# Rolling the unrolled batch, chunk and unit loops of a two-layer gated cross-attention kernel into hardware loops

## The chip, the cores and the metric

One core of one Trainium2 chip runs the whole program. The metric is the device time of one execution in microseconds, as the median over the runs.

## The reference, cut to what matters

The input `x` is [4, 1024, 256] (4096 tokens). Two gated layers are added to it, one after the other:

```python
# layer 0: cross-attention to 64 context rows, 16 heads of 16, then 16 experts, 4 chosen per token
x = x + tanh(g_xattn[0]) * attention0(layernorm(x), ctx)
x = x + tanh(g_ffn[0])   * experts(layernorm(x))
# layer 1: attention over context and x (64 + 1024 keys), causal, then a quantised linear map
dots = einsum('bhid,bhjd->bhij', q, k) * d ** -0.5
dots = where(j_idx > i_idx + mem_len, -inf, dots)
x = x + tanh(g_xattn[1]) * (einsum('bhij,bhjd->bhid', softmax(dots), v) @ Wout + bout)
x = x + tanh(g_ffn[1])   * quantised_linear(layernorm(x))
```

## The kernel before, in words

The program is written engine by engine. Every stage is a block with one instruction list for each of TensorE (PE), VectorE (DVE), ScalarE (ACT), GpSimd (POOL) and SyncE (SP); the engines meet only through semaphores, and all five meet at the end of a block. A wait names a semaphore and a value. In a list written out by a Python loop this value is a constant; in a hardware loop (`Fori`) it is computed into a register from the loop's counter.

The stages, in order, with their semaphore prefix:

- `a` (lines 409 to 775), first cross-attention. 8 chunks of 512 tokens (4 batches, 2 halves each). `chunks` at L455 drives all engines but SP: for each chunk PE transposes and projects the next chunk's queries (L634, L642), makes scores (L651, L653), transposes the probabilities of this one (L661), multiplies with the values (L679) and the output weights (L689), while DVE does the softmax (L574, L576, L582).
- `e` (lines 777 to 1262), the experts. It is written out and the change does not touch it.
- `r` (lines 1263 to 1470), layer norm and the projections to q, k and v. 4 batches. DVE first adds four fetched expert rows to each token (`combine`, L1382 to L1393, 32 additions of a tile of 128x256 in a batch, L1391), normalises, and splits results into a high and a low half (L1405, L1414); ACT takes the high halves (L1358, L1365).
- `c` (lines 1568 to 1881), the causal attention. 16 units (4 batches, 4 groups of 4 heads). For a unit PE makes two kinds of scores: with queries as rows (S, L1766 for the mask and L1771), of which DVE takes the maxima (L1717) one unit ahead, and transposed (T, L1785), of which ACT takes the exponentials (L1696). POOL clears the keys above the diagonal (L1667) and PE multiplies with the values (PV, L1857). The order of T, PV and S on PE is a table written out by hand (`ORDER`), the same for each unit. T uses three banks of PSUM in turn, so a T product waits until ACT has read the bank three products back (`c_exp`); an exponential waits for its product (`c_t_full`) and the first one of a step also for the PV that still reads its buffer (`c_pv`); a PV on the diagonal waits for POOL (`c_diag`).
- `o` (lines 1883 to 2036), the output projection and the last layer norm: 8 chunks, `chunks` at L1899.
- `f` (lines 2038 to 2110), the quantised map: 8 chunks.

Which loops are hardware loops before: SP in `a`, `r`, `c` and `f`; POOL in `r`, `c` and `o`; DVE in `c` (L1749, 14 turns of one unit). Written out are: all other engines in `a`; ACT, DVE and PE in `r`; ACT and PE in `c`; ACT, DVE and PE in `o`; DVE and PE in `f`.

Two helpers matter. `hold` (L112) is a wait that stands as an instruction of its own if its value is in a register: then a semaphore `tick`, which nobody reads, is counted up with it. `units` (L1589) is a hardware loop of 5 turns with 3 units in each (the three buffers of `q`, `k` and values), and the last unit written out:

```python
def hold(eng, sem, n, tick):
    eng.wait_ge(sem, n)
    if not isinstance(n, int):
        eng.sem_inc(tick, 1)
...
def units(eng, body):
    with eng.Fori(0, TRIPLES) as i:
        for r in range(NBUF):
            body(i * NBUF + r, r, i)
    for u in range(TRIPLES * NBUF, UNITS):
        body(u, u % NBUF, u // NBUF)
```

The functions that the change touches follow.

## Time and profile before

| what | value |
|---|---|
| median of 3 runs | 1649.39 us (1635.34, 1649.39, 1651.86) |
| the profiled execution | 1635.34 us, its span 1633.6 us |
| PE, DVE, ACT, POOL busy in the span | 70%, 64%, 39%, 32% |
| mean granted TensorE clock | 0.844 of full speed |
| stages (us of the span) | `a` 28 to 240, `e` to 790, `r` 797 to 956, `c` 962 to 1520, `o` 1524 to 1588, `f` 1590 to 1633.6 |

The profiled execution is the fastest of the three and lies 14.05 us below their median. What surrounds the span is 1.7 us. A busy share of an engine counts neither register nor semaphore instructions nor branches.

### The profile page before, as it was taken

To read this page: it belongs to the slowest core of one execution; us is meant where nothing else is said; L and a number is where in the kernel's file an instruction comes from. 1 tells how busy PE (TensorE), PEld (TensorE's weight loads), DVE (VectorE), ACT (ScalarE), POOL (GpSimd) and SP (SyncE) were. 2 spreads that over 40 slices of the span, in tenths; PEclk is the share of its full clock that TensorE was granted. 3 is DMA by queue.
4 is the path that set the end of the run, shared out by engine and by line. 5 is a ranking of instruction groups with operands and counts; after the bars stand their busy time and mean duration, and the time that the engine had idled before them with its cause. 6 is when DMAs were issued, how large, how long until landed. Compare 5 with 4: busy or idle time off the path is not lost. (4 is left out here: it accounts for less than half of the span.)

```text
span 1633.6 us, 24610 instructions
## 1 busy us (share of the span) xinstructions
PE 1139.3 (70%) x8159; PEld 574.3 (35%) x8159; DVE 1038.6 (64%) x2003; ACT 636.3 (39%) x1273; POOL 529.0 (32%) x607
## 2 busy tenths in 40 slices
PE   3799973333226767767157656989998898898767
PEld 2455552121114434444024322333333333332556
DVE  4899966344414444444378727788887888882475
ACT  0455542112101111211113221677677677767440
POOL 1334324577625555655311142111111111121010
PEclk7999996566558789878568775899999999999998
DMA  6010101122367666673347661111211111110003
GB/s 194 20 40 20 39 1 55 62 97 86 141 189 171 123 144 150 145 145 71 135 180 253 209 181 36 36 36 38 69 36 37 53 53 36 41 31 2 0 1 103
DMA packets 190215, 141.18 MB, mean 86 GB/s; under 512 B 127369, under 2 KB 162956, under 8 KB 190107
## 3 DMA queue, kind: packets, MB, share of 16 engines
q1 hardware_dynamic: 164906, 81.49, 20.8%
q0 software_dynamic: 18848, 50.70, 8.8%
q10 hardware_dynamic: 6352, 7.54, 1.4%
q8 instruction: 68, 1.11, 0.3%
q14 instruction: 41, 0.33, 0.1%
HBM read 53.56 MB, written 69.01 MB: 75 GB/s over the span
## 5 line engine op out<-in xcount | busy, mean ns | idle before, releaser
L1717 DVE TENSOR_REDUCE small<-ps 128x2 f32<-128x960 f32 (+6 forms) x384 | 383.4, 1042 | 69.7 <-PE ps L1771 67.9
L1696 ACT ACTIVATE region<-ps 128x512 f32<-128x512 f32 (+5 forms) x768 | 343.3, 532 | 117.2 <-PE ps L1785 115.4
L1667 POOL TENSOR_SCALAR_AFFINE_SELECT region<-region 128x512 f32<-128x512 f32 (+2 forms) x160 | 87.7, 548 | 443.4 <-ACT region L1696 443.4
L868 POOL DMA_INDIRECT token_rows<-region,small x174 | 171.3, 984 | 158.4 <-DVE small L1083 108.0
L1785 PE MATMUL ps<-region 50*128 50x512 f16 (+5 forms) x896 | 192.5, 326 | 42.4 <-ACT region L1696 41.7
L1857 PE MATMUL ps<-region 128*32 128x512 f32 (+5 forms) x1792 | 187.3, 490 | 7.9 <-POOL region L1667 7.2
L1208 PE MATMUL ps<-region 128*128 128x384 f16 x696 | 149.5, 375 | 40.2 <-DMA region<-expert_rows 39.6
L1771 PE MATMUL ps<-region 48*128 48x480 f16 (+6 forms) x896 | 149.3, 337 | 5.0 <-DVE small L1717 4.5
L860 POOL DMA_INDIRECT expert_rows<-region,small x128 | 129.2, 1009 | 44.6 <-issue 37.5
L1219 PE MATMUL ps<-region 128*128 x522 | 81.2, 311 | 85.4 <-DVE region L1098 84.3
L914 ACT ACTIVATE region<-ps 128x384 f32<-128x384 f32 x58 | 28.5, 491 | 236.6 <-PE ps L1208 111.5
L1785 PEld LDWEIGHTS ps<-region 50*128 50x128 f16 (+1 forms) x896 | 54.4, 95 | 178.0 <-ACT region L1696 150.6
L1208 PEld LDWEIGHTS ps<-region 128*128 x696 | 75.8, 111 | 100.6 <-issue 68.5
L472 POOL TENSOR_TENSOR region<-region,small 128x1024 f32<-128x1024 f32 x32 | 61.0, 1917 | 118.0 <-DVE small L585 118.0
L1098 DVE COPY region<-ps 128x768 f32<-128x768 f32 x58 | 55.4, 955 | 63.3 <-remote 53.5
L1219 PEld LDWEIGHTS ps<-region 128*128 128x128 f16 x522 | 54.0, 109 | 113.4 <-issue 101.5
L1766 PE MATMUL ps<-small 64*128 64x128 bf16 (+1 forms) x768 | 74.5, 248 | 23.8 <-DMA region<-v_parts 18.7
L228 POOL TENSOR_TENSOR rstd<-ve,half 128x4 f32<-128x4 f32 x24 | 24.5, 1021 | 182.2 <-DVE ve L218 174.7
L1771 PEld LDWEIGHTS ps<-region 48*128 48x128 f16 x896 | 52.4, 97 | 62.6 <-DVE small L1717 32.9
L1456 PE MATMUL ps<-region 128*128 128x512 f16 (+1 forms) x240 | 58.8, 416 | 17.0 <-DVE region L1414 11.3
L1088 DVE SCALAR_TENSOR_TENSOR region<-ps,region 128x384 f32<-128x384 f32 x58 | 32.1, 554 | 57.6 <-ACT region L914 36.4
L653 PE MATMUL ps<-region,small 128*128 128x512 f32 x128 | 65.4, 592 | 0.0
(243 smaller groups left out, 1682.2 us busy)
## 6 DMA issues: line engine op xcount, KB each, us to landing
region<-token_rows POOLq DMA_DIRECT2D x16, 1024.0 KB, 7.7
v_parts<-region SPq DMA_DIRECT2D x16, 576.0 KB, 5.8
region<-v_parts SPq DMA_DIRECT2D x16, 576.0 KB, 4.2
region<-k_parts SPq DMA_DIRECT2D x96, 68.0 KB, 2.2
region<-q_parts SPq DMA_DIRECT2D x96, 64.0 KB, 2.1
k_parts<-region SPq DMA_DIRECT2D x16, 272.0 KB, 3.5
x_sb<-in_x ACTq DMA_DIRECT2D x8, 512.0 KB, 9.0
region<-in_w13T SPq DMA_DIRECT2D x16, 256.0 KB, 3.1
```

Source lines behind the costliest of these rows:

```text
L653: ins = nc.tensor.matmul(o, qT[:, m, j * P:(j + 1) * P], kbd[:, m, bass.ds(b, 1), :].rearrange("p a n -> p (a n)"), start=False, stop=True)
L860: nc.gpsimd.indirect_dma_start(out=xs, out_offset=bass.IndirectOffsetOnAxis(ap=sloti[:, b, at_:at_ + 1], axis=0), in_=rows[:, b, j, :], in ...
L868: nc.gpsimd.indirect_dma_start(out=ys, out_offset=bass.IndirectOffsetOnAxis(ap=home[:, g % HOMES, j:j + 1], axis=0), in_=y_out[:, b, j, :] ...
L1208: ins = nc.tensor.matmul(ps[:, 2 + 2 * (g % 2) + half_, 0:GROUP], w, xgT[:, g % G_BUFS, part, kh, :], start=n == 0, stop=n == 5)
L1219: ins = nc.tensor.matmul(ps[:, 6 + j // 2, (j % 2) * D:(j % 2 + 1) * D], (hgh, hgl)[part][:, g % 2, j * P:(j + 1) * P], flat((w2h, w2l)[lo ...
L1667: nc.gpsimd.affine_select(out=t, in_=t, compare_op=ALU.is_ge, fill=0.0, base=r0, pattern=[[0, G], [1, w]], channel_multiplier=-1).then_inc ...
L1696: nc.scalar.activation(dst, src, ACT.Exp, scale=SCALE).then_inc(s_exp, 1)
L1717: nc.vector.tensor_reduce(nmp[:, qt, :, p0:p0 + np_, place], s_pair(n + first)[:, :, 0:np_ * nk] .rearrange("p e (h k) -> p e h k", h=np_) ...
L1766: nc.tensor.matmul(o, mask_id[rows[half], part, :], mask_dg[rows[half], part, 0:np_, :], start=part == 0, stop=False, skip_group_check=True)
L1771: ins = nc.tensor.matmul(banks[half][:, p * nk:(p + 1) * nk], qa[r, v, p0 + p, qt * P:(qt + 1) * P], ka[r, v, p0 + p, k0:k0 + nk], start=n ...
L1785: ins = nc.tensor.matmul(o, ka[rr, tbuf, pair, kt * P:kt * P + rows], qa[rr, tbuf, pair, q0:q0 + nq], start=True, stop=True)
L1857: ins = nc.tensor.matmul(ps[32 * h:32 * h + 32, O_BANK, q0 - hf * CH:q0 - hf * CH + nq], vg[0:rows, buf, (kt * G + h) * 32:(kt * G + h + 1 ...
```

## The change: what it does

Nine loops that Python wrote out become hardware loops, each for the engines named below. No matrix product, no vector operation and no transfer is added, removed or put in another order.

```diff
@@ hold
     eng.wait_ge(sem, n)
-    if not isinstance(n, int):
-        eng.sem_inc(tick, 1)
+    eng.sem_inc(tick, 1)
@@ stage a, chunks: POOL, ACT, DVE, PE (3 turns of two chunks)
-                for b in range(B - 1):
+                with eng.Fori(0, B - 1) as b:
                     for h in range(2):
                         body(b * 2 + h, h, b, b + h, True)
@@ stage r, ACT (4 turns)
-                for b in range(B):
+                with act.Fori(0, B) as b:
@@ stage r, DVE (3 turns), PE (4 turns)
-                for b in range(B - 1):
+                with dve.Fori(0, B - 1) as b:
                     batch(b, True)
...
-                for b in range(B):
+                with eng.Fori(0, B) as b:
@@ stage c, ACT (5 turns of three units)
-                for u in range(UNITS):
-                    body(u, u % NBUF, u // NBUF)
+                units(act, body)
@@ stage c, PE (4 turns of three units, then two units written out)
-                for u in range(UNITS - 2):
+                with pe.Fori(0, TRIPLES - 1) as i:
+                    for r in range(NBUF):
+                        u = i * NBUF + r
+                        run(plan, u * N_RING + N_FIRST, u, r, i)
+                for u in range((TRIPLES - 1) * NBUF, UNITS - 2):
                     run(plan, u * N_RING + N_FIRST, u, u % NBUF, u // NBUF)
@@ stage o, chunks: ACT, DVE, PE (3 turns of two chunks)
-                for b in range(B - 1):
+                with eng.Fori(0, B - 1) as b:
@@ stage f, DVE (3 turns), PE (4 turns)
-                for b in range(B - 1):
+                with dve.Fori(0, B - 1) as b:
...
-                for b in range(B):
+                with pe.Fori(0, B) as b:
```

The lines of the changed file lie one lower before stage `c` and two lower in it. What is new in the instruction lists is register arithmetic (REGISTER_ALU, and ISA, which is several such operations in one) ahead of what waits for a value or uses an address that moves with the counter. Semaphore instructions that only wait are not listed by themselves; a wait is named at the next row.

PE in stage `c`, one piece of the middle of a unit, before. L1785 is a T product, L1766 and L1771 are S, L1857 is PV:

```order
L1785 MATMUL ps<-region 128x448 [waits c_exp] x2
L1857 MATMUL ps<-region 32x320 [waits c_diag]
L1857 MATMUL ps<-region 32x320 x3
L1771 MATMUL ps<-region 128x416 [waits c_s_read]
L1771 MATMUL ps<-region 128x416
L1785 MATMUL ps<-region 128x512 [waits c_exp] x2
```

The same piece in the changed kernel (L1783 is T, L1769 is S, L1855 is PV, L117 is in `hold`):

```order
L1834 REGISTER_ALU
L1783 MATMUL ps<-region 128x448 [waits c_exp]
L1834 REGISTER_ALU
L1783 MATMUL ps<-region 128x448 [waits c_exp]
L117 REGISTER_ALU
L1855 MATMUL ps<-region 32x320 [waits c_diag]
L1855 MATMUL ps<-region 32x320 x3
L1759 REGISTER_ALU
L1769 MATMUL ps<-region 128x416 [waits c_s_read]
L1769 MATMUL ps<-region 128x416
L1834 REGISTER_ALU
L1783 MATMUL ps<-region 128x512 [waits c_exp]
```

Each product that waits has a register addition ahead of it, and between the two T products of a pair one stands too. The wait for `c_diag`, which the first PV product carried, is now a semaphore instruction of its own (by `hold`) ahead of it.

ACT in stage `c`, one step of four exponentials and the first of the next, before:

```order
L1696 ACTIVATE region<-ps 128x448 [waits c_t_full,c_pv]
L1696 ACTIVATE region<-ps 128x448 [waits c_t_full] x3
L1696 ACTIVATE region<-ps 128x512 [waits c_t_full,c_pv]
```

and in the changed kernel:

```order
L1686 REGISTER_ALU
L1688 REGISTER_ALU [waits c_pv]
L1695 ACTIVATE region<-ps 128x448 [waits c_t_full]
L1688 REGISTER_ALU
L1695 ACTIVATE region<-ps 128x448 [waits c_t_full]
L1688 REGISTER_ALU
L1695 ACTIVATE region<-ps 128x448 [waits c_t_full]
```

Where the first exponential of a step had a semaphore instruction ahead of it for one of its two waits, the wait for `c_pv` is now carried by a register addition, and the exponential itself waits for its product.

DVE in stage `r`, the additions of `combine`, in the changed kernel; before they stood as a run of eight with nothing between them:

```order
L117 REGISTER_ALU
L1390 ISA [waits r_combined]
L1390 SCALAR_TENSOR_TENSOR x_sb<-region,weights,x_sb 128x256
L117 REGISTER_ALU
L1390 ISA [waits r_combined]
L1390 SCALAR_TENSOR_TENSOR x_sb<-region,weights,x_sb 128x256
```

Each addition now has a register addition, a semaphore instruction that waits for the addition two before it, and one for its address.

## Rows read from the trace of the kernel before

**Rows 1.** The page's first part: span, and busy time of each engine.

```profile
span 1633.6 us, 24610 instructions
PE 1139.3 (70%) x8159; PEld 574.3 (35%) x8159; DVE 1038.6 (64%) x2003; ACT 636.3 (39%) x1273; POOL 529.0 (32%) x607
```

**Rows 2.** Busy time by stretch: the stages that the change touches.

```profile
62.00:240.00 178.00, 163.98 (x778) 99.10 (x777) 151.98 (x238) 99.19 (x166) 60.82 (x39) 0.98 0.09 27
...
797.00:956.00 159.00, 97.25 (x520) 54.28 (x520) 113.29 (x292) 42.85 (x82) 24.51 (x36) 0.74 0.65 211
962.00:1520.00 558.00, 476.77 (x4605) 169.22 (x4606) 419.92 (x481) 360.96 (x803) 111.38 (x180) 0.94 0.16 44
1524.00:1588.00 64.00, 50.22 (x251) 39.72 (x248) 47.03 (x133) 26.99 (x39) 8.55 (x9) 0.93 0.00 1
1590.00:1633.60 43.60, 30.11 (x128) 25.77 (x128) 21.92 (x29) 0.00 (x0) 0.38 (x1) 0.85 0.29 97
```

**Rows 3.** Waits, 12 units of stage `c` (1060 to 1439 us).

```profile
engine line waited for: us in total, times, longest us
PEld ps L1785 <- ACT region L1696: 107.1, 167, 1.1
ACT region L1696 <- PE ps L1785: 85.7, 120, 1.4
DVE small L1717 <- PE ps L1771: 37.0, 102, 0.6
...
PEld ps L1857 <- POOL region L1667: 15.5, 48, 0.4
```

**Rows 4.** Timeline of one step of stage `c`.

```profile
1178.28 0.69 DVE L1741 TENSOR_TENSOR region<-ps,small 128x512 f32 x1
...
1180.21 0.64 POOL L1667 TENSOR_SCALAR_AFFINE_SELECT region<-region 128x512 f32<-128x512 f32 x1 [1.28 <-ACT region L1696]
...
1180.90 0.16 PEld L1857 LDWEIGHTS ps<-region 128*32 128x32 f32 x8 [0.38 <-POOL region L1667]
...
1181.56 0.35 PE L1785 MATMUL ps<-region 50*128 50x448 f16 x2
...
1182.01 1.85 ACT L1696 ACTIVATE region<-ps 128x448 f32<-128x448 f32 x4 [0.63 <-PE ps L1785]
...
1182.89 0.74 PE L1857 MATMUL ps<-region 128*32 128x320 f32 x8
```

**Rows 5.** Timeline, stage `e`: a product behind a semaphore and a register instruction.

```profile
602.20 0.96 DVE L1098 COPY region<-ps 128x768 f32<-128x768 f32 x1
...
603.41 0.88 PEld L1219 LDWEIGHTS ps<-region 128*128 128x128 f16 x9 [1.00 <-issue]
```

**Rows 6.** Timeline of DVE around the end of its hardware loop's turn.

```profile
1209.36 0.36 DVE L1739 RECIPROCAL small<-ps 128x32 f32<-128x32 f32 x1
1209.86 0.69 DVE L1741 TENSOR_TENSOR region<-ps,small 128x512 f32 x1
1210.92 1.23 DVE L1717 TENSOR_REDUCE small<-ps 128x2 f32<-128x1024 f32 x1 [0.37 <-PE ps L1771]
```

**Rows 7.** DMA queues that load instructions, 1060 to 1439 us: packets, MB, share of 16 engines.

```profile
q8 instruction: 27, 0.44, 0.5%
q14 instruction: 7, 0.06, 0.0%
```

**Rows 8.** The page's third and sixth part: the same queue over the span, and a short transfer.

```profile
q8 instruction: 68, 1.11, 0.3%
...
region<-q_parts SPq DMA_DIRECT2D x96, 64.0 KB, 2.1
```

**Rows 9.** Timeline of DVE, stage `r`.

```profile
856.04 6.41 DVE L1391 SCALAR_TENSOR_TENSOR x_sb<-region,weights,x_sb 128x256 f32<-128x256 f32 x16
862.49 1.41 DVE L211 BATCH_NORM_STATS2 stats<-x_sb 128x6 f32<-128x256 f32 x4
```

**Rows 10.** Timeline of DVE, stage `o`: one chunk.

```profile
1554.96 0.38 DVE L215 BATCH_NORM_AGGREGATE mv<-stats 128x2 f32<-128x6 f32 x4
1555.38 0.17 DVE L218 TENSOR_SCALAR ve<-mv 128x4 f32<-128x4 f32 x1
1556.68 1.38 DVE L223 TENSOR_SCALAR xn<-x_sb,mv,rstd 128x256 f32<-128x256 f32 x4 [1.13 <-POOL rstd L228]
1557.97 1.21 DVE L1962 TENSOR_REDUCE small<-region 128x1 f32<-128x1024 f32 x1
1559.10 1.40 DVE L1956 SCALAR_TENSOR_TENSOR x_sb<-ps,tg,x_sb 128x512 f32<-128x512 f32 x2
1560.54 1.41 DVE L211 BATCH_NORM_STATS2 stats<-x_sb 128x6 f32<-128x256 f32 x4
1561.97 0.38 DVE L215 BATCH_NORM_AGGREGATE mv<-stats 128x2 f32<-128x6 f32 x4
```

## The prediction

> **What bounds the kernel now.** I read the page's busy shares first: no engine is busy all the time [rows 1], so the end is set stage by stage. The busy times by stretch come next [rows 2]. Stage `a` is PE's (164.0 of 178 us), with DVE close behind (152.0). In `r` DVE has 113.3 of 159 us, and PE only 97.3. Stage `c` is a third of the time: PE 476.8 of 558 us, DVE 419.9, ACT 361.0. In `o` PE has 50.2 and DVE 47.0 of 64 us, in `f` PE 30.1 of 43.6. Stage `e`, the longest, isn't touched.
>
> In `c` the waits say how the engines pass the work [rows 3]: over 12 units PE's weight loads for T wait 107.1 us for ACT, and ACT waits 85.7 us for those products. Neither is the bound alone; the ring of T, exponential, mask and PV is, and what matters is each delay in it. One step shows the ring [rows 4]: POOL masks until 1180.85, PE's PV begins at 1180.90, the pair of T products behind it at 1181.56, ends at 1181.91, and ACT begins at 1182.01. A unit takes 31.6 us, from DVE's multiplication at 1178.28 to the same one at 1209.86 [rows 4, 6].
>
> **What the change adds on the instruction lists.** In the changed PE loop of `c`, three units have 255 register additions, 15 fused register instructions and 36 semaphore instructions; before, a unit had 10 semaphore instructions and no register arithmetic. So PE goes from 10 to 102 such instructions a unit. ACT gets 184 additions and 6 fused ones for three units, and loses its 14 semaphore instructions a unit. DVE in `r` gets 50 fused, 48 additions and 32 semaphore instructions a batch. These counts are the program's, not the trace's.
>
> **What one of them costs.** No row shows it directly, so I bound it by neighbours. Where a PE product waits with nothing ahead of it, it starts 0.05 us after its releaser (1180.85 to 1180.90) [rows 4]. In stage `e` a product stands behind a semaphore and a fused register instruction: DVE's copy ends at 603.16 and the product starts at 603.41, 0.25 us later [rows 5]. The difference of 0.20 us for two is 0.10 us each, the upper end. The lower end is nothing, since arithmetic that stands ahead of a wait can be done while the engine still works. DVE's loop shows both: the multiplication at L1741, behind a fused instruction that carries the wait, starts 0.14 us after the reciprocal's end (1209.72 to 1209.86), and the turn of the loop right after it is covered, since the next maximum is put down to PE [rows 6]. So an addition in the shadow of work costs nothing, one between a release and the work that it releases costs up to 0.10 us.
>
> **Stage c, each step.** Of the 10 PV on the diagonal in a unit, the wait now stands in a semaphore instruction ahead. It matters where PE is really waiting for POOL: 48 times in 12 units [rows 3], 4 a unit, so 4 x 0.10 = 0.4 us. Between the two T products of a pair stands an addition. Behind a PV (0.74 us long, [rows 4]) PE has work queued and the addition is hidden; where it isn't, the second product starts 0.10 us late and I give this 0.3 us a unit, three or so such pairs. Against it ACT gains: now its first exponential starts 0.10 us after the product's end (1181.91 to 1182.01) [rows 4], with a semaphore instruction between; without it, by the 0.05 us of a plain wait, it could start 0.05 us earlier. There are 14 first exponentials in a unit, of which I count half, 7 x 0.05 = 0.35 us. Net 0.35 us a unit; over the 12 units that PE loops, 4 us. Ends: ACT gains in full and PE loses nothing, -0.7 us a unit or -8 us; every one of PE's 92 new instructions exposed, 9.2 us a unit or +110 us. The value is near the low end because PE's waits are for ACT and POOL [rows 3], and behind each of them stand products of 0.35 to 0.74 us [rows 4] in whose shadow the next additions fall.
>
> **Loading instructions.** Here a rule speaks against the change. The two queues that load instructions move 27 packets of 16 KB and 7 of 8 KB in the 379 us of 12 units [rows 7], which is PE's and ACT's straight code; DVE, POOL and SP loop in that time and load nothing. So a loop that is short stays on the core. The longest of those has 119 instructions. At 64 bytes each (27 packets of 16 KB are 6,900 of that size; PE has 12 x 558 = 6,700 in that time, 274 products and their weight loads a unit and 10 waits) the new bodies are 1,950 instructions or 122 KB for PE in `c` and 342 or 21 KB for ACT. No row shows the turn of a loop of such a length. The Trainium skill, "Runtime: NRT & Kernel Launch", section "Instruction fetch mechanics", says that a taken branch to code outside the two blocks held makes the engine wait for a DMA. By that rule each turn of the long bodies stalls; without it none does. I price a stall from rows: a packet of 16 KB takes 1.1 us of one engine (0.3% of 16 engines and 1633.6 us over 68) [rows 8], and a short transfer takes 2.1 us from issue to landing [rows 8]. So 1 to 3 us, and I take 2.5. PE turns 3 times and ACT 4 times in `c`: 7 x 2.5 = 17.5 us, of which both engines' stalls fall partly together, since they are in the same unit: I take 10 us, and 0 to 21 as the ends.
>
> **Stages a, r, o, f.** In `a` PE is the bound and its products are long; some four additions a chunk stand behind a release from DVE (one for each of the four scores): 4 x 0.10 x 6 chunks = 2.4 us. In `r` DVE's additions go at 6.41 / 16 = 0.40 us each [rows 9]. Each now waits for the one two before it, then takes a semaphore and a fused instruction: 0.25 us at the price of [rows 5], less than the 0.40 us of the one between, so the pace should hold. What is exposed is at the ends: behind each of two combines, twice in each layer norm, and at the four fetched pieces, some 10 x 0.10 = 1 us a batch, 3 us in all. In `o` DVE's chain is a chunk's bound (7.0 us from 1554.96 to 1561.97, of which only 1.13 is idle) [rows 10]; three exposed places a chunk, 6 chunks: 1.8 us. In `f` 4 turns of short work, 0.5 us. The jumps back of the short loops, 27 in all, cost DVE's nothing now [rows 6]; I allow 2 us for the places where an engine has no work queued.
>
> **Sum.** 2.4 + 3 + 4 + 10 + 1.8 + 0.5 + 2 = 24 us over the profiled execution's 1635.34 us: 1659 us. That execution is the lowest of three and 14 us below the median; the median of the changed kernel should lie as far above its own best, so I forecast 1649.4 + 24 = 1673 us, 1.5% slower. Its own range is 1655 to 1695.
>
> **The rivals.**
> 1. Everything is hidden, loading too: only 2 to 6 us come, 1653 us. For it: DVE's loop in `c` with an addition for nearly each operation shows no idle time but PE's [rows 6], and the loops of today load nothing [rows 7]. Against it: 102 instructions a unit on the engine that the ring goes through.
> 2. PE's instruction list becomes the bound in `c`. If a third of the 110 us above is exposed, 1649 + 37 + 20 = 1706 us; in full 1780. For it: [rows 5]. Against it: rows of PV and S of 0.35 to 0.74 us between the waits. It decides once the queue ahead of PE is empty at most waits.
> 3. The core holds so little that each body longer than two blocks or across their edges is loaded again. Then the bodies of `a` and `r` (PE's some 550 instructions, DVE's 137 and 203) also load at each turn: 9 more stalls, 16 in all at the upper price of 3 us, 48 us, of which overlaps take 8, plus the 14 us of small costs: 1703 us. For it: the packets are no larger than 8 or 16 KB [rows 7]. Against it: a loop of 119 instructions, nearly a block of 128, most likely lies across an edge and still loads nothing. The Trainium skill's section named above has it so for code outside two blocks.
> 4. Faster. The place is ACT's first exponential of each step: the semaphore instruction ahead of it is gone, 14 x 0.05 x 15 units = 10.5 us, in a ring in which ACT waits 85.7 us in 12 units for T [rows 3]. If PE's additions all fall in the shadow of PV and long bodies stay on the core, the rest costs nothing: 1639 us. It decides where product to exponential is on the ring at every step, and needs the first term above to be zero.
>
> **How the numbers follow.** Forecast 48%, rival 1 22%, rival 2 13%, rival 3 9%, rival 4 8%. About 1% is what the runs here tell from no change (the three before differ by 1.0%), 1633 and 1666 us. The forecast lies for three quarters above 1666, with rivals 2 and 3 that gives slower 0.58; faster is half of rival 4, 0.05; within 1% the rest, 0.37. The range of 1644 to 1712 leaves out rival 4's better half and most of rival 2.
>
> **What would show it.** In the changed profile: a turn of a unit in `c` of 31.9 to 32.2 us for PE inside a loop, and each third turn 2 to 4 us longer, with a packet on the PE queue right at it; ACT's first exponential of a step 0.05 us after the product's end; DVE's additions in `r` still 0.40 us apart; `a` about 2 us longer, `r` 3, `o` 2, `e` the same. It would be wrong if the third turn is as long as the others (no reload, then 1660 or so), if additions in `r` go at over 0.5 us (then 96 of them alone cost 10 us), if PE's idle time put down to "issue" in `c` grows by tens of us (rival 2), or if units get shorter (rival 4).

## The result, and the profile after

The changed kernel takes 1692.5 us (median of four, 1691.1 to 1701.1) against 1649.3 us: ratio 1.0295, 95% interval 1.0236 to 1.0355. It is slower by 43 us; the forecast said 24. The profiled execution takes 1701.0 us.

The page's first part and the two queues that load instructions in the window of [rows 7] (packets, MB, share of 16 engines; q8 is PE's, q14 the other engines'):

```profile
span 1699.4 us, 27938 instructions
PE 1163.4 (68%) x8147; PEld 587.5 (35%) x8159; DVE 1039.1 (61%) x2003; ACT 640.8 (38%) x1277; POOL 526.6 (31%) x607
...
q8 instruction: 36, 0.59, 0.7%
q14 instruction: 17, 0.14, 0.2%
```

ACT has four instructions more than in [rows 1], and the queue that ACT's code comes by (q14) brings 17 packets where there were 7 [rows 7]. Busy times by stretch, with the columns of [rows 2] (`a`, `r`, all of `c`):

```profile
62.00:240.00 178.00, 161.54 (x759) 96.88 (x770) 152.90 (x237) 98.92 (x166) 61.18 (x39) 0.98 0.09 27
797.00:980.00 183.00, 102.65 (x558) 57.50 (x559) 119.09 (x303) 44.85 (x86) 36.22 (x48) 0.74 0.56 183
980.50:1581.80 601.30, 492.87 (x4600) 176.72 (x4600) 419.10 (x481) 365.16 (x808) 110.95 (x180) 0.89 0.16 44
```

All engines do the same work in `c` as before; the stage takes 601 us where it took 562, and the mean granted clock is 0.89 for 0.94. From where ACT leaves one stage to where it leaves the next, the stages took (us, before and after): `a` 213.0, 214.8; `e` 542.8, 563.4; `r` 176.6, 178.5; `c` 562.5, 601.3; `o` 68.8, 72.0; `f` and the end 43.8, 43.3 (what lies between `o` and `f`, 2.3 us in both, is left out). Without `e`, whose code is the same, that is 45.2 us, about the difference of the medians.

The unit is read at the same multiplication of DVE as in [rows 6], here L1739:

```profile
1101.71 0.69 DVE L1739 TENSOR_TENSOR region<-ps,small 128x512 f32 x1
1138.17 0.69 DVE L1739 TENSOR_TENSOR region<-ps,small 128x512 f32 x1
1175.70 0.69 DVE L1739 TENSOR_TENSOR region<-ps,small 128x512 f32 x1
1207.05 0.69 DVE L1739 TENSOR_TENSOR region<-ps,small 128x512 f32 x1
1243.44 0.69 DVE L1739 TENSOR_TENSOR region<-ps,small 128x512 f32 x1
```

The undisturbed unit is shorter than before: 31.35 us (1175.70 to 1207.05) for 31.65 (two units took 63.29 in the profile before). But of three units one takes 36.4 us, in which ACT's list jumps back, and one 37.5, in which PE's does. ACT and then PE at their jumps:

```profile
1124.61 2.06 ACT L1695 ACTIVATE region<-ps 128x512 f32<-128x512 f32 x4 [0.49 <-PE ps L1783]
1128.62 0.60 ACT L1677 ACTIVATE small<-ps 128x512 f32<-128x512 f32 x1 [1.94 <-PE ps L1855]
1131.53 1.28 ACT L1695 ACT_TABLE_LOAD   x1 [2.32 <-issue]
1132.83 2.06 ACT L1695 ACTIVATE region<-ps 128x512 f32<-128x512 f32 x4
```

```profile
1133.48 0.60 PE L1783 MATMUL ps<-region 50*128 50x512 f16 x1 [4.20 <-ACT region L1695]
...
1135.59 1.96 PE L1817 MATMUL ps<-ident,small 128*128 128x128 f32 x8 [0.43 <-DVE small L1715]
1139.60 0.29 PE L1783 MATMUL ps<-region 50*128 50x64 f16 x4 [2.05 <-issue]
1142.70 1.94 PE L1855 MATMUL ps<-region 128*32 128x512 f32 x8 [2.82 <-issue]
```

ACT ends at 1129.22, waits 2.32 us for nothing that the profile shows ("issue"), and then loads the table of the exponential, 1.28 us: a load stands in the loop, once a turn (the four more instructions). Meanwhile PE waits 4.20 us for ACT. PE's own jump, whose branch takes 3.6 us from 1135.7 in the record, shows as 2.05 us of "issue" behind the transpositions at L1817, and four products later it waits 2.82 us more. In each of the two waits one packet of 16 KB comes on PE's queue, at 1136.8 and at 1140.3. What PE's clock does meanwhile (the third column from the end):

```profile
1122.00:1130.00 8.00, 7.06 (x75) 2.45 (x71) 6.79 (x8) 4.62 (x9) 0.41 (x1) 1.00 0.03 9
1130.00:1134.00 4.00, 0.52 (x5) 0.46 (x7) 0.49 (x1) 2.46 (x4) 0.00 (x0) 0.84 0.39 109
1134.00:1142.00 8.00, 3.40 (x22) 2.32 (x19) 2.87 (x4) 1.34 (x4) 0.83 (x2) 0.50 0.43 121
1142.00:1146.00 4.00, 3.30 (x24) 0.81 (x25) 0.46 (x1) 0.87 (x2) 0.00 (x0) 0.50 0.00 0
1146.00:1154.00 8.00, 7.67 (x82) 2.61 (x79) 7.15 (x8) 6.19 (x15) 2.31 (x4) 0.98 0.01 2
```

PE was busy 0.52 of 4 us while it waited for ACT, and then the granted clock is 0.50 (1.2 of 2.4 GHz) from 1134 to 1146. So the eight PV that begin at 1142.70 take 1.94 us, where eight of the same size took 1.06 at 1125.89.

One step of the ring and the additions of `r`, against [rows 4] and [rows 9]:

```profile
1210.35 0.35 PE L1783 MATMUL ps<-region 50*128 50x448 f16 x2
1210.74 1.85 ACT L1695 ACTIVATE region<-ps 128x448 f32<-128x448 f32 x4 [0.66 <-PE ps L1783]
...
877.95 6.63 DVE L1390 SCALAR_TENSOR_TENSOR x_sb<-region,weights,x_sb 128x256 f32 x16
```

ACT starts 0.04 us behind the product (1210.70 to 1210.74) where it was 0.10. Additions in `r` go at 0.41 us each for 0.40.

### The profile page after: what moved, and what is told of

It reads as the page before. It is cut to its first block and busy times, and to the rows that moved or that the text cites. A ratio compares the mean times of both kernels' runs of the same rounds, so it can differ in the third digit from the quotient of the medians.

```text
span 1699.4 us, 27938 instructions
## 1 busy us (share of the span) xinstructions
PE 1163.4 (68%) x8147; PEld 587.5 (35%) x8159; DVE 1039.1 (61%) x2003; ACT 640.8 (38%) x1277; POOL 526.6 (31%) x607
## 5 line engine op out<-in xcount | busy, mean ns | idle before, releaser
L1783 PE MATMUL ps<-region 50*128 50x512 f16 (+5 forms) x896 | 193.0, 333 | 53.8 <-ACT region L1695 46.5
L1855 PE MATMUL ps<-region 128*32 128x512 f32 (+5 forms) x1792 | 195.5, 510 | 18.2 <-POOL region L1666 9.0
L1769 PE MATMUL ps<-region 48*128 48x480 f16 (+6 forms) x896 | 147.4, 341 | 5.2 <-DVE small L1715 4.5
L1783 PEld LDWEIGHTS ps<-region 50*128 50x128 f16 (+1 forms) x896 | 54.1, 96 | 196.4 <-ACT region L1695 150.3
L1207 PEld LDWEIGHTS ps<-region 128*128 x696 | 77.6, 113 | 94.3 <-issue 62.8
L1769 PEld LDWEIGHTS ps<-region 48*128 48x128 f16 x896 | 51.6, 99 | 62.5 <-DVE small L1715 42.6
L652 PE MATMUL ps<-region,small 128*128 (+1 forms) x128 | 65.4, 592 | 1.9 <-ACT small L510 0.9
```

What stands on the lines that cost most here:

```text
L652: ins = nc.tensor.matmul(o, qT[:, m, j * P:(j + 1) * P], kbd[:, m, bass.ds(b, 1), :].rearrange("p a n -> p (a n)"), start=False, stop=True)
L1207: ins = nc.tensor.matmul(ps[:, 2 + 2 * (g % 2) + half_, 0:GROUP], w, xgT[:, g % G_BUFS, part, kh, :], start=n == 0, stop=n == 5)
L1769: ins = nc.tensor.matmul(banks[half][:, p * nk:(p + 1) * nk], qa[r, v, p0 + p, qt * P:(qt + 1) * P], ka[r, v, p0 + p, k0:k0 + nk], start=n ...
L1783: ins = nc.tensor.matmul(o, ka[rr, tbuf, pair, kt * P:kt * P + rows], qa[rr, tbuf, pair, q0:q0 + nq], start=True, stop=True)
L1855: ins = nc.tensor.matmul(ps[32 * h:32 * h + 32, O_BANK, q0 - hf * CH:q0 - hf * CH + nq], vg[0:rows, buf, (kt * G + h) * 32:(kt * G + h + 1 ...
```

## The experiments

The theory after this reading: the jumps of the two long bodies make up the 39 us of `c` (ACT 5 us in its unit and some in the next, PE 6 or more), the undisturbed unit has gained, and `a`, `r` and `o` are 7 us longer. Each median is compared only with that of the kernel before on the same chip, since the kernel before ran at 1646 to 1672 us on different ones; so the table has ratios. "Stage c" is the time between the ends of `r` and `c` in one profile, the units are distances of DVE's multiplication as above.

| kernel | ratio, 95% | stage c | unit undisturbed | with ACT's jump | with PE's jump |
|---|---|---|---|---|---|
| before | 1 | 562.5 | 31.65 | | |
| before_again | | 581.9 | 31.6 to 32.6 | | |
| changed | 1.0295 (1.0236 to 1.0355) | 601.3 | 31.35 | 36.0 to 36.5 | 37.5 to 39.3 |
| after_again | 1.0293 (1.0212 to 1.0373) | 607.3 | 31.35 | 36.3 to 36.7 | 38.8 to 39.3 |
| act_list | 1.0180 (1.0123 to 1.0238) | 601.6 | 31.82 | | 41.2 to 43.3 |
| pe_list | 1.0136 (1.0064 to 1.0209) | 579.6 | 31.27 | 36.1 to 36.4 | |
| c_list | 1.0053 (1.0016 to 1.0089) | 569.2 | 31.75 | | |
| c_only | 1.0204 (1.0136 to 1.0273) | 603.4 | 31.34 | 36.3 to 36.7 | 37.5 to 38.7 |
| swap | 0.9889 (0.9844 to 0.9934) | 558.8 | 31.09 | | |
| act_turns | 0.9864 (0.9819 to 0.9909) | 550.3 | 31.09 | | |
| preload | 1.0213 (1.0157 to 1.0269) | 599.8 | 31.35 | 34.5 to 35.4 | 38.2 to 40.6 |
| a_only | 0.9985 (0.9951 to 1.0019) | 566.7 | 31.58 | | |
| mixed | 0.9955 (0.9920 to 0.9991) | 552.9 | 31.28 | | |
| one_unit | 1.0109 (1.0038 to 1.0180) | 576.7 | 31.35 | | 38.7 to 39.8 |
| pad56 | 1.0312 (1.0228 to 1.0395) | 608.4 | 31.35 | 36.1 to 36.6 | 40.1 to 42.0 |
| pad120 | 1.0259 (1.0163 to 1.0356) | 606.1 | 31.35 | 36.0 to 36.5 | 37.7 to 39.0 |
| pad44 | 1.0179 (1.0107 to 1.0252) | 591.7 | 31.35 | 32.9 to 34.2 | 38.3 to 40.1 |
| pad44_pe | 1.0029 (0.9983 to 1.0074) | 575.8 | 31.28 | 33.0 to 33.9 | |

### Which loop: act_list, pe_list, c_list, c_only

In each one or both of these edits is undone (in c_only the edits of `c` alone are made in the kernel before):

```diff
-                units(act, body)
+                for u in range(UNITS):
+                    body(u, u % NBUF, u // NBUF)
...
-                with pe.Fori(0, TRIPLES - 1) as i:
-                    for r in range(NBUF):
-                        u = i * NBUF + r
-                        run(plan, u * N_RING + N_FIRST, u, r, i)
-                for u in range((TRIPLES - 1) * NBUF, UNITS - 2):
+                for u in range(UNITS - 2):
                     run(plan, u * N_RING + N_FIRST, u, u % NBUF, u // NBUF)
```

> The changed kernel with ScalarE's part of stage c written out again (PE stays a loop). My theory, the jump back of the long ACT body: each of its 4 jumps costs about 2.6 us until the next instruction, 1.3 us for an ACT_TABLE_LOAD that stands in the loop, and what follows from both, 5 us in all, 4 x 5 = 20 us. Expected 1692.5 - 20 = 1672 us, long DVE turns only at PE's jumps (3 in place of 7). Rival one, register and semaphore instructions on the lists cost a steady bit in each unit: then ACT's list gives back little, within 4 us of the changed kernel, and the long turns stay. Rival two, only one engine's stalls matter (they overlap): then nothing changes while PE's jumps remain, 1692 us.

> The changed kernel with TensorE's part of stage c written out again (ACT stays a loop). My theory: each of PE's 3 jumps costs 6.2 us, 3 x 6.2 = 19 us: 1674 us. Rival one, the 92 extra register and semaphore instructions of PE in a unit cost a steady bit: then the units between the jumps (31.34 us in the changed kernel) get shorter by as much as they cost, and the gain is over 19 us. If these cost nothing, the undisturbed units stay at 31.3 us.

> The changed kernel with both of stage c's long loops written out again; the loops of a, r, o and f stay. My theory: the whole 39 us of stage c go and 7 us of a, r and o stay: 1649 + 7 = 1656 us, 1.004 of the kernel before. Rival, that the small loops, or stage e behind them, cost more than the stages' own spans show: over 1665 us.

> The kernel before with only PE's and ACT's loops of stage c made hardware loops. My theory: it has stage c's 39 us and nothing else: 1649 + 39 = 1688 us; its stage e is as long as before. Rival, that the 20 us by which stage e is longer in the changed kernel's profile are due to the other loops: then c_only and the kernel before have a short e in every profile, and the changed kernel and its other variants a long one.

c_list comes as expected: without the two long loops 0.53% is left, some 9 us. c_only gives 34 us (expected 39). pe_list comes near its number too, and its undisturbed units are hardly shorter than the changed kernel's (31.27 for 31.35): PE's loop with its registers costs 0.1 us a unit. act_list misses in stage `c`: 601.6 us, as with ACT's loop. Two things took the place of ACT's jumps: the undisturbed unit is 0.47 us longer with ACT's list, and each jump of PE, now alone, costs 10.4 us over it:

```profile
1100.07 0.69 DVE L1740 TENSOR_TENSOR region<-ps,small 128x512 f32 x1
1131.89 0.69 DVE L1740 TENSOR_TENSOR region<-ps,small 128x512 f32 x1
1173.99 0.69 DVE L1740 TENSOR_TENSOR region<-ps,small 128x512 f32 x1
```

In the changed kernel the two jumps lie one behind the other and hide each other in part: three units took 105.3 us there, 11.3 over three undisturbed ones, where alone they cost 10.4 (PE) and 6.0 (ACT, 5.0 and 1.0 in the next unit, means of four).

### Why the undisturbed unit is shorter: swap

```diff
-                        if n == 0 or t_list[n - 1][0] != k:
-                            act.wait_ge(s_pv, u * len(steps) + k + 1)
                         for half in range(2):
                             act.wait_ge(s_tfull, u * N_T + 2 * n + half + 1)
+                            if half == 0 and (n == 0 or t_list[n - 1][0] != k):
+                                act.wait_ge(s_pv, u * len(steps) + k + 1)
```

> The kernel before, all loops written out, with one change: ACT's two waits ahead of the first exponential of a step stand in the other order, so that the semaphore instruction ahead of it waits for the PV (c_pv) and the exponential itself for its product (c_t_full), as in the changed kernel. In the runs so far an undisturbed unit of stage c takes 31.75 us with ACT's list and 31.27 us with ACT's loop. If that order of waits is why, units here take 31.3 us, 0.35 less than the 31.65 of the kernel before, and 16 of them 6 us: about 1642 us, ratio 0.996. If the gain comes from the register form itself, units stay at 31.65 us and the time does not move.

Units take 31.09 us, 0.56 less than before: the order of the two waits is the cause of nearly all of it. A unit of the kernel before takes 31.57 and 31.71 in turn; in a_only, with the same code in `c`, all take 31.57, so 0.07 us hangs on something else. Against 31.57 the order is worth 0.48 us, and so it is between c_list and pe_list (31.75, 31.27) and between act_list and the changed kernel (31.82, 31.35), which differ by ACT's list. The table load at the start of `c` in this kernel, and the step of [rows 4]:

```profile
962.61 1.28 ACT L1696 ACT_TABLE_LOAD   x1
...
1139.06 0.69 DVE L1741 TENSOR_TENSOR region<-ps,small 128x512 f32 x1
...
1170.15 0.69 DVE L1741 TENSOR_TENSOR region<-ps,small 128x512 f32 x1
...
1173.37 0.35 PE L1785 MATMUL ps<-region 50*128 50x448 f16 x2
1173.76 1.85 ACT L1696 ACTIVATE region<-ps 128x448 f32<-128x448 f32 x4 [0.57 <-PE ps L1785]
```

The exponential starts 0.04 us behind its product (before 0.10), 3.61 us behind the multiplication (before 3.73). And the table load, at 962.61 here, stood behind the wait for the first product in the kernel before, whose rows are:

```profile
1010.00 1.28 ACT L1696 ACT_TABLE_LOAD   x1 [47.33 <-PE ps L1785]
1011.30 2.52 ACT L1696 ACTIVATE region<-ps 128x512 f32<-128x512 f32 x6
```

The ratio, 0.989 or 14 us, is more than the 6 us expected: the 13 units behind the first multiplication give 7, and what lies ahead of it, the first units with the table load, 5.8. How much of that is the table load, no run separates.

### Short bodies and the table: act_turns, preload, one_unit, mixed

```diff
-                for u in range(UNITS):
-                    body(u, u % NBUF, u // NBUF)
+                with act.Fori(0, UNITS) as u:
+                    body(u, None, None)
...
-                credit(nc.scalar.activation(junk[:, 1:2], half[:, 0:1], ACT.Copy), s_exp, T_FREE)
+                credit(nc.scalar.activation(junk[:, 1:2], half[:, 0:1], ACT.Exp), s_exp, T_FREE)
```

act_turns has both edits in the kernel before; preload the second alone in the changed kernel; one_unit both in the changed kernel; mixed is one_unit with PE's list written out.

> The kernel before, in which only ACT's part of stage c is a hardware loop, of 16 turns of one unit (115 instructions a body in place of 342), with the table of the exponential loaded ahead of the loop. My theory: a body of this length stays on the core and no table is loaded in it, so no turn is longer than another, and the units take 31.3 us: stage c 562 - 6 = 556 us, the whole about 1642 us. Rival, any ACT turn in this ring costs microseconds (with a body of 342 instructions it was 5 to 6 us): 16 x 5 = 80 us more, 1725 us. Rival between them, only the register instructions at a turn cost, 0.3 us each: 1647 us.

> The changed kernel, with one junk activation ahead of ACT's loop of stage c that makes the table of the exponential be loaded there, once, and no longer in each turn. My theory: of the 5 to 6 us of each of ACT's four jumps the table load of 1.28 us is a part that adds: 4 x 1.3 to 4 x 1.8 = 5 to 7 us less in stage c (601 to 595 us), the whole 1686 us. Rival: the table load falls where ACT would wait for PE anyway; then stage c stays at 601 us. Rival: the table load is what makes up the whole jump; then 4 x 5 = 20 us less.

> The changed kernel with PE's long loop kept in stage c and only ACT's loop short (one unit a turn, table ahead). act_list showed that without ACT's jumps each of PE's four long turns grows to 41 to 43 us, so that ACT's list gave nothing back in stage c (601.6 us). My theory, the stalls of the two engines hide each other: stage c is act_list's 601.6 us less ACT's faster form, 16 x 0.5 = 8, and 4 at the start of the stage: 590 us, three long turns of 41 to 43 us. Rival, the stalls add: stage c loses ACT's 5 us four times, 601 - 20 = 581 us, and the long turns stay at 37 to 39 us.

> The changed kernel with the two long bodies of stage c taken out: PE's list written out again, ACT's loop with one unit a turn and the exponential's table loaded ahead of it; a, r, o and f stay loops. My theory: costs and gains add. Stage c as in act_turns, 550 to 557 us, with units of 31.1 to 31.3 us and no long turn; a, r and o together 6 to 8 us longer: 1627 + 7 = 1634 to 1638 us, 0.993 of the kernel before, so faster than it. Rival: loops cost together more than each alone: 1645 us or more.

A hardware loop of 16 turns in the ring costs nothing if its body is short; the turns are all alike:

```profile
1111.25 0.69 DVE L1741 TENSOR_TENSOR region<-ps,small 128x512 f32 x1
1142.34 0.69 DVE L1741 TENSOR_TENSOR region<-ps,small 128x512 f32 x1
1173.44 0.69 DVE L1741 TENSOR_TENSOR region<-ps,small 128x512 f32 x1
```

act_turns is 1.4% faster than the kernel before (19 us, where 7 were expected) and the fastest of all, though its interval overlaps with swap's. preload takes 1.4 us out of ACT's unit (34.9 in the mean for 36.3), the table load; in stage `c` that hardly shows (599.8): PE's three jumps are 2.8 us longer together in this profile, and its start and its end, which varies (below), 1.5. one_unit gives stage `c` 24.6 us back, the rival's 20 rather than my 11: PE's jumps cost 7.3 to 8.4 us there and not act_list's 10.4. The units account for 18 of the 24.6; the other 6.4 lie in the end of the stage, which varies. Why the same PE list pays less beside ACT's short loop isn't settled. mixed, where seven of the nine loops are kept as they are and ACT's is cut to one unit, is 0.45% faster than the kernel before (0.1 to 0.8); I had expected 0.7%.

### Stage e: a_only, before_again, after_again

```diff
@@ stage a, chunks
-                for b in range(B - 1):
+                with eng.Fori(0, B - 1) as b:
```

> The kernel before, with only the loops of stage a made hardware loops. In the profiles so far stage e takes 542 to 546 us in the kernels whose stage a is written out (before, c_only, swap, act_turns) and 541 to 563 us in the five whose stage a is a loop. My theory: stage a itself is 1 to 2 us longer and stage e only varies from run to run, so the median is 1 to 3 us over before's, ratio 1.001. Rival: the loops of stage a leave something behind (the transfers of stage e start otherwise) that makes stage e 9 us longer on average: ratio 1.006, and e over 548 us in this profile.

> The kernel before as it is, for a second profile on the same chip. Its first profile was the fastest of its runs, with the granted clock at 1.00 in the last 50 us of stage c where the other kernels' profiles had 0.71 to 0.90. Expected: units of 31.65 us as before, a, r, o as before within 1 us, and, if the last 50 us of stage c vary from run to run, 57 to 62 us from the last turn of DVE's loop to the stage's end in place of 55.6.

> The changed kernel as it is, on the same chip as the others of this call and with a second profile. Expected: stage c 601 us within 3, a, r and o 2, 2 to 4 and 3 us over before's, ratio 1.030 to the kernel before within its interval, and a stage e that differs from the first profile's 563 us by as much as it does between kernels that share its code.

a_only is not slower, though `e` takes 570.7 us in its profile; on its chip all three profiles have 571 to 576 us, on that of before_again and after_again 565 and 573. And preload, where all loops of the change stand, has the shortest `e` of all, 540.6 us. So `e` goes by chip and execution. The 20 us of the first two profiles aren't the change's. The ratio repeats (1.0293), though after_again's stages `c` and `r` are longer than I expected (607.3 us for 601; `r` 5.1 over before_again's for 2 to 4). But stage `c` of before_again is 581.9 us, with the same program as the 562.5:

```profile
1200.00:1430.00 230.00, 206.78 (x2065) 75.77 (x2062) 188.60 (x217) 160.20 (x359) 39.03 (x72) 0.99 0.16 47
1440.00:1490.00 50.00, 44.96 (x429) 15.69 (x428) 39.55 (x48) 34.57 (x76) 7.62 (x14) 0.97 0.10 30
1510.00:1560.00 50.00, 44.18 (x244) 9.08 (x236) 3.77 (x8) 29.46 (x65) 5.87 (x11) 0.64 0.00 1
```

In the stage's last 50 us the granted clock is 0.64, where the first profile had 1.00; from DVE's last turn to the stage's end it takes 66.4 us for 55.6 (57 to 62 expected), and some units take 32.4 for 31.65, with the clock at 0.50 for 3.4 us across their ends. This is one execution, 14 us above its kernel's median on that chip; but swap, whose PE code is the same, has 0.66 in its last 50 us as well and takes 65 us, act_turns on the same chip 57. All kernels lie between 55.6 and 66.4 in that last stretch, so the 7 us that the first two profiles differ by there (62.8 for 55.6) can't be put down to the change.

### What makes a jump long: turns, places

Neither computes anything of the reference but the copy of the input to the output; ACT and PE run loops of small independent instructions.

```diff
+            for m, n in enumerate(ACT_BODIES):
+                with act.Fori(0, TURNS) as i:
+                    act.wait_ge(s_a, i + (m * TURNS + 1))
+                    for k in range(n):
+                        ins = nc.scalar.activation(dst[:, k:k + 1], src[:, 0:1], ACT.Copy)
+                    ins.then_inc(s_a, 1)
```

> No part of the computation is done: the input is copied to the output. Beside that, ACT runs loops of four turns with bodies of 100, 200, 260, 340, 420, 520 and 800 small activations, and TensorE loops with bodies of 240, 480, 560, 680, 800, 1000, 1400 and 2000 instructions (weight loads and products of 4 columns). Each turn waits for the one before. Read from it: the time between the branch and the next instruction. By the two kernels the bodies of 91, 119, 203, 292 and 473 instructions came back in 0.15 to 0.33 us and those of 342 (ACT) and 2035 (PE) in 2.6 and 3.6 us. Theory one, each engine holds a fixed number of instructions: one length on ACT between 203 and 342, one on PE between 473 and 2035, under which every jump is 0.3 us and over which every one is 2 to 4 us. Theory two, what counts is where the body lies in blocks of 256 instructions (16 KB): then the boundary is blurred, and jumps of one body all cost the same, but a shorter body can cost more than a longer one.

> No part of the computation is done: the input is copied to the output. ACT runs eight loops of the same body of 343 instructions one behind the other, and four of 263; PE six loops of 1500 to 2000 instructions. In turns, ACT's body of 343 came back at once (a turn of 31.87 us) while one of 263 waited 2.5 and 1.6 us at each jump, and its queue fetches 8 KB each 128 instructions; PE's fetches 16 KB each 256, and no turn up to 1403 instructions fetched anything, one of 2003 waited 4.2 and 1.3 us. Theory one, it counts in how many blocks of 128 the body lies: the eight equal bodies, whose starts shift by some 90 instructions, differ, some turn in 31.9 us and some in 34 us or more, all turns of one loop alike. Theory two, something else was with the body of 263 (its place behind the shorter loops): then all eight are alike. For PE I expect the bound between 1503 and 2003, at 7 blocks, 1792 instructions, by theory one.

turns, ACT (a run on one row is a loop that never waits): the body of 260 activations waits twice at each of three jumps; the next loop, of 340, doesn't:

```profile
142.11 0.57 ACT L175 ACTIVATE dst<-src 128x1 f32<-128x1 f32 x5 [2.35 <-issue]
144.08 23.91 ACT L175 ACTIVATE dst<-src 128x1 f32<-128x1 f32 x255 [1.40 <-issue]
...
198.69 0.57 ACT L175 ACTIVATE dst<-src 128x1 f32<-128x1 f32 x5 [2.46 <-issue]
200.67 99.46 ACT L175 ACTIVATE dst<-src 128x1 f32<-128x1 f32 x1060 [1.41 <-issue]
```

places, ACT: eight loops of the same 340 activations. The second and the fifth turn without a wait (in the rows of 2040, which hold the last turn of one loop, four of the next and the first of the one after), the first waits once, the third twice:

```profile
35.58 31.84 ACT L175 ACTIVATE dst<-src 128x1 f32<-128x1 f32 x340 [1.49 <-issue]
68.88 31.84 ACT L175 ACTIVATE dst<-src 128x1 f32<-128x1 f32 x340 [1.46 <-issue]
102.37 191.21 ACT L175 ACTIVATE dst<-src 128x1 f32<-128x1 f32 x2040 [1.65 <-issue]
295.15 0.95 ACT L175 ACTIVATE dst<-src 128x1 f32<-128x1 f32 x9 [1.57 <-issue]
297.26 31.00 ACT L175 ACTIVATE dst<-src 128x1 f32<-128x1 f32 x331 [1.16 <-issue]
...
498.02 191.21 ACT L175 ACTIVATE dst<-src 128x1 f32<-128x1 f32 x2040 [1.67 <-issue]
```

So equal bodies differ by where they lie, theory one. ACT's packets (8 KB) come every 128 instructions. In the first turn of the two loops that never wait they come twice (at instruction 94 and 225, 86 and 214 of 343), so their bodies meet two edges of blocks and lie in three; in that of the six others they come three times. These fetch again at each jump, which costs 1.4 to 1.8 us, or 2.8 to 3.3 where the first packet of the body comes right at its start (15, 17). The loops of turns fit once the edges are counted instead of the packets: in that of 263 they come at 16 and 130, and the next edge, 128 further, is still in the body; in that of 343 they come at 119 and 247, the edge before and the edge behind lie outside (a packet at 10 belongs to the one before).

On PE (16 KB every 256 instructions) no body up to 1603 instructions waits at a jump; those of 1703 and 1803 wait at one of three jumps, 4.4 and 3.9 us, those of 1903 and 2003 at each, and that of 2003 twice, 3.8 to 4.2 and 1.1 to 1.7 us. Here I had expected the bound at 1792, so it lies lower; and that one loop waits at one of its jumps and not at the others fits neither theory. Its cause is open.

### The same in the kernel: pad56, pad120, pad44, pad44_pe

The same lines in the changed kernel, with 56, 120 or 44 idle activations (pad44_pe has PE's list written out as well):

```diff
+                for n in range(44):
+                    nc.scalar.activation(filler[:, n:n + 1], half[:, 0:1], ACT.Copy)
                 credit(nc.scalar.activation(junk[:, 1:2], half[:, 0:1], ACT.Copy), s_exp, T_FREE)
```

> The changed kernel with 56 idle activations (one element of each partition) put ahead of ACT's loop of stage c, where ACT waits for some 45 us anyway. They move the loop's body by 56 instructions and change nothing in it. In places, the same body of 343 instructions turned at once or stalled by where it lay: its queue's fetches came at instruction 53, 93, 5, 45, 85, 125, 37 and 77 of a body (modulo 128), and the two loops with 85 and 93 never stalled. In the changed kernel the fetches come at 16 of ACT's body (144 and 272); with 56 more ahead they should come at 88. My theory: then ACT's loop is held and its jumps cost only the table load of 1.3 us each; stage c shrinks from 601 to about 582 us (576.7 of one_unit and 4 tables), the DVE turns that took 36.4 us take 32.6, and the kernel is 19 us faster than after_again. Rival, that ACT's jumps cost 5 us for another reason (register set-up, the semaphores at the turn): the turns stay at 36.4 us.

> The control to pad56: 120 idle activations ahead of ACT's loop, which put the fetches at 24 of the body, among the places that stall. My theory: everything as in after_again, turns of 36.4 us at ACT's jumps, stage c 601 us, same median within 3 us. If the padding itself does something (the clock, the start of the stage), it shows here as well.

> As pad56, with 44 idle activations. In pad56 the queue's fetches came at 86, 214 and 340 of a body of 342 instructions: the last block was touched by its last two instructions, so the body still lay in four blocks and stalled as before. With 44 the fetches come at 98 and 226, the next would be at 354, behind the body's end: it lies in three blocks. My theory (three blocks of 128 are held): no fetch in a turn, DVE's turns at ACT's jumps go from 36.3 to about 32.6 us (the table load stays), and the long turns at PE's jumps stay. Rival: position is not the cause in this kernel; 36.3 us as in pad56, pad120 and after_again.

> pad44 with PE's list written out again, so that only ACT's jumps are left. In pe_list each of the four costs 5.0 us in its turn and 1.0 in the next. My theory: without the fetch about 1.5 us of them are left, the table load: turns of 31.3, 32.6 and 31.4 us in place of 31.3, 36.3 and 32.3. Rival as for pad44: nothing changes against pe_list.

pad120 is as the changed kernel, as said (its median lies 8 us below after_again's, where 3 was expected; the intervals overlap). pad56 missed: nothing is gained, and its trace says why: a third packet still comes at instruction 340 of 342. pad44, which differs from it by 12 idle instructions, turns without fetching; ACT at its jump:

```profile
1104.72 2.06 ACT L1698 ACTIVATE region<-ps 128x512 f32<-128x512 f32 x4 [0.49 <-PE ps L1786]
1108.72 0.60 ACT L1680 ACTIVATE small<-ps 128x512 f32<-128x512 f32 x1 [1.94 <-PE ps L1858]
1109.34 1.28 ACT L1698 ACT_TABLE_LOAD   x1
1110.63 2.07 ACT L1698 ACTIVATE region<-ps 128x512 f32<-128x512 f32 x4
...
1184.41 0.69 DVE L1742 TENSOR_TENSOR region<-ps,small 128x512 f32 x1
1217.51 0.69 DVE L1742 TENSOR_TENSOR region<-ps,small 128x512 f32 x1
```

The 2.32 us of "issue" are gone, the table load stays. ACT's queue moves 36 packets in the span for 55, and the unit with ACT's jump takes 33.4 us in the mean for 36.4 (32.6 was expected). The ratio is 1.018, about 1% below the changed kernel's 1.029 and 1.030, though the kernel does more. pad44_pe confirms it without PE's jumps (33.5 us for 36.3; the unit behind still takes 32.4). Its four units with a jump are 11 us shorter together than pe_list's, but its stage `c` only 4 (575.8 for 579.6), since its first units take 2 us more and its last stretch, which varies, 5 (64.9 for 59.9).

## Why the prediction was right or wrong

It had the direction and held the time in its range, but with 24 us for 43. By its steps:

- **The ring is the bound of a unit in `c`.** Right: 0.06 us taken from the exponential's start gives 0.48 us a unit, so by my estimate from these two figures some eight of the 14 first exponentials stand on the ring.
- **"Net 0.35 us a unit; over the 12 units that PE loops, 4 us."** Wrong in sign. The unit is 0.30 us shorter. ACT's gain is 0.48, not 0.35; PE's waits, put at 0.7 a unit, cost 0.18 for the semaphore instructions of `hold` (c_list 31.75 for a_only's 31.57, mixed 31.28 for act_turns' 31.09) and 0.07 for the loop's registers (act_list 31.82 for c_list's 31.75). The wait behind POOL did grow (where PV's weight load followed POOL's end by 0.05 us, 33 times in the stage, it now follows by 0.12), but in the shadow that the prediction allowed for only in part. Besides, what lies ahead of DVE's first multiplication in `c`, the table load among it, gives 5.6 us, a term that the prediction did not have.
- **"7 x 2.5 = 17.5 ... I take 10 us, and 0 to 21 as the ends."** This step failed. The seven jumps were counted right, and packets come in their waits. But they cost 41 us, not 10: by so much the units with a jump are over the undisturbed ones in the changed kernel's first profile: 5.1, 6.2, 5.1, 6.2, 4.6, 8.0, 5.1 and 1.0 for the unit behind the last. Less 4 us for 13 shorter units and 5.6 for the start, and with 7 for the end that varies, that is the 39 us of stage `c`. The price of one was taken from one transfer. A jump waits twice, one behind the other (2.05 and 2.82 us on PE); the ring behind it runs empty; and PE has the granted clock of 0.50 for 12 us around its jump. PE's jump alone costs 10.4 us (act_list), ACT's 6.0 (pe_list). That both fall together in part was right.
- **The table load in ACT's loop** was overlooked: 1.28 us a turn, which makes 1.4 of ACT's 5 us (preload); the fetch is 3.0 of them (pad44). The other 0.6 isn't assigned.
- **"a loop that is short stays on the core".** Right for all short bodies (`a` with up to 473 instructions on PE, `r`, `o`, `f`, and DVE's 203 instructions in `r`), but the rule isn't one of length alone. The prediction quoted the Trainium skill, "Runtime: NRT & Kernel Launch", section "Instruction fetch mechanics", for two blocks that are held. Here ACT turned a body in three blocks of 128 at once and not one in four, and PE turned one of 1603 instructions (at least seven blocks of 256), so the two blocks don't hold. The same section gives a capacity of 512 instructions for most engines and 2048 for PE; the longest bodies held here are below that (343 and 1603), and PE's of 1703 and 1903 waited though they are shorter than 2048.
- **Stages `a`, `r`, `o`, `f`: 9.7 us with the short jumps.** Near: over all profiles `a` is 0.9 us longer where it is a loop (214.3 for 213.4), `r` 3.1 (179.9 for 176.8), `o` 2.4 (71.1 for 68.7), `f` none: 6.4 us. The additions of `r` kept their pace, as said.
- **The rivals.** "All hidden" and "PE's list becomes the bound" fell: with the two long loops the kernel is 43 us slower, and c_list, without them, 0.5%; PE's loop costs 0.07 us a unit. The third, at 1703 us, came near the number for a reason that isn't there: the bodies of `a` and `r` don't load again. The fourth named a real gain, worth 1.1% by itself (swap), which the jumps outweigh here.

What stays open: PE's long body was neither shortened nor shifted in the kernel, so that its jump waits for a fetch is read from the packets and from the loops of turns and places, while for ACT pad44 shows it. Also open are why PE's jump costs 10.4 us beside ACT's list and 7.3 to 8.4 beside ACT's short loop, what makes a PE loop of 1703 instructions wait at one of three jumps, how the price splits into waits, the refilling of the ring and the clock, and what holds the clock at 0.64 in some executions at the end of `c`.

## What to carry to other kernels

Before a loop is rolled, count its body in instructions against what the core is seen to hold, look for a table load that falls into it, and price a jump that fetches at several transfers in a row plus the drained pipeline, not at one. A body cut to one unit (ACT's 115 instructions) was rolled at no cost; one that was slightly too long was saved by where it starts. And of two waits ahead of one instruction, the one that comes last belongs on the instruction itself: that alone, with the table load that moved with it, was worth 1.1%.

## What the runs showed of the hardware that I had not expected

- Equal loops of 343 ACT instructions take 31.87 or up to 35.2 us a turn, by their place among blocks of 128 instructions; 12 idle instructions decide between a unit of 36.4 and one of 33.4 us in the kernel.
- After a stall of PE the granted clock is at 0.50 for 12 us (1134 to 1146), although PE is busy again from 1142.7.
- Two executions of the same kernel, on different chips, differ by 19 us in stage `c` (562.5 and 581.9) with the granted clock of 1.00 and 0.64 in its last 50 us, so a stage of one profile is no measure to 10 us. The distances of undisturbed units repeat to 0.02 us where the clock is 1.00, but for the kernel before, where 31.57 and 31.71 take turns.
